# Experts' attention over fifteen head-query tiles in four units, with the division done in token rows

### What does this kernel compute?

```python
def _L1_ffn_ref(x, router_prob, norm_w, norm_b, q_w, q_b, k_w, k_b, v_w, v_b, o_w, o_b):
    ...                              # q, k, v of all tokens: (b, t, d), each expert from its first m columns
    q = q.reshape(b, t, h, dh).transpose(0, 2, 1, 3)       # t = 1024, h = 8 heads, dh = 32
    k = k.reshape(b, t, h, dh).transpose(0, 2, 1, 3)
    v = v.reshape(b, t, h, dh).transpose(0, 2, 1, 3)
    attn = jnp.einsum('bhqd,bhkd->bhqk', q, k) * scale
    attn = jax.nn.softmax(attn, axis=-1)
    attn_out = jnp.einsum('bhqk,bhkd->bhqd', attn, v)
    attn_out = attn_out.transpose(0, 2, 1, 3).reshape(b, t, d)
    for e in range(e_cnt):
        sl = slice(e * n, (e + 1) * n)
        m = d // 2 ** e
        xm = attn_out[:, sl, :m]
        out = jnp.einsum('bnm,om->bno', xm, o_w[:m, :m]) + o_b[:m]
        out = jnp.pad(out, ((0, 0), (0, 0), (0, d - m)))
        outs.append(out + x[:, sl, :])
    return jnp.concatenate(outs, axis=1)
```

### What was edited?

Of the 32 head-query tiles, only the 15 that an output reads are computed: head 0 for four experts, head 1 for three, heads 2 and 3 for two, heads 4 to 7 for expert 0 alone. They form four units with 512, 384, 2x256 and 4x128 query columns a key tile. Each of the 32 steps makes one key tile's scores of a unit and one exponential. Value products come once in two steps, for two key tiles; in a unit of one head, even and odd key tiles go to the two halves of the columns and are added by a product with a folded identity. The sums are turned to token rows, divided there by VectorE, and turned back by PE and copied by ScalarE before the output products. GpSimd no longer widens denominators, but issues the stacks of heads 4 to 7 (24 transfers, 6 a head) from its own queue, ahead of its last additions. The output products of experts 1 to 3 move behind the last value product, their three stores are one. The scores use two banks, and three once all maxima are taken (before, four in the last pair).

```diff
-class ExpertPairs:
-    PAIRS = HE // 2
-    PAIRS_OF_TILE = P // HDE // 2
+class ExpertUnits:
+    UNITS = ((0,), (1,), (2, 3), (4, 5, 6, 7))
+    STEPS = len(UNITS) * NT
+    VISITS = NT // 2
+    SIDE = 2 * HDE
+    LAG, TURN_LAG, BACK_LAG = 2, 3, 3
...
+    def __init__(self):
+        self.visit_at = {u * NT + 2 * v + 1 + self.LAG: (u, v) for u in range(len(self.UNITS)) for v in range(self.VISITS)}
+        self.turn_at = {(u + 1) * NT - 1 + self.LAG + self.TURN_LAG: u for u in range(len(self.UNITS) - 1)}
+        self.back_at = max(self.turn_at) + self.BACK_LAG
...
+    def queries(self, head):
+        return P * sum(D >> e > head * HDE for e in range(NE))
+    def width(self, u):
+        return self.queries(self.UNITS[u][0])
+    def cells(self, u):
+        return [(s, t) for s in range(len(self.UNITS[u])) for t in range(self.width(u) // P)]
+    def maxes(self, u):
+        return 2 * len(self.cells(u))
...
+        items, base = [], 0
+        for u in range(len(self.UNITS)):
+            items += [(base + r + (self.TURN_DELAY + 0.5 if u and r == self.maxes(u) else 0), u, r) for r in range(self.maxes(u) + 1)]
+            base += self.maxes(u) + 1
+        return [(u, r) for _, u, r in sorted(items)]
+    def items_by(self, n):
+        return min(len(self.stream()), self.maxes(0) + 1 + self.START + 3 * (n + 1) // 2)
...
-        HLe = [{n: sb_in(r3, f"split_e{f}_{n}", [P, own if n[0] == "q" else T], F32R) for n in ("qH", "qL", "kH", "kL")} for f in range(NF)]
-        q_e_slot = [sb_in(r3, f"q_e_slot{p}", [P, 2, own], F32R) for p in range(ExpertPairs.PAIRS)]
-        k_e_slot = [sb_in(r3, f"k_e_slot{p}", [P, 2, T], F32R) for p in range(ExpertPairs.PAIRS)]
-        probs_e = [sb_in(r3, f"probs_e{s}", [P, 2, own]) for s in range(ExpertPairs.PROBS)]
+        HLe = [{n: sb_in(r3, f"split_e{f}_{n}", [P, q_cols[f] if n[0] == "q" else T], F32R) for n in ("qH", "qL", "kH", "kL")} for f in range(NF)]
+        q_e = [sb_in(r3, f"q_e{u}", [P, len(heads), se.width(u)], F32R) for u, heads in enumerate(se.UNITS)]
+        k_e = [sb_in(r3, f"k_e{u}", [P, len(heads), T], F32R) for u, heads in enumerate(se.UNITS)]
+        probs_e = [sb_in(r3, f"probs_e{s}", [P, own]) for s in range(NT)]
...
+        osum_e = sb_in(r3, "osum_e", [P, own])
+        maxes_e = sb_in(r3, "maxes_e", [P, 2, 4 * NE])
...
+        def expert_stacks(queue, heads):
+            seen = set()
+            for h in heads:
+                u = next(u for u, members in enumerate(se.UNITS) if h in members)
+                s, f, row = se.UNITS[u].index(h), h * HDE // P, h * HDE % P
+                for level, made in (("H", e_high), ("L", e_low)):
+                    for name, parts, stack in (("k", se.K_PARTS, k_e[u]), ("q", se.Q_PARTS, q_e[u])):
+                        if (f, level, name) not in seen:
+                            queue.wait_ge(made.sem, made.at(E_PROJECTIONS.index((name, f)) + 1))
+                            seen.add((f, level, name))
+                        n = T if name == "k" else se.width(u)
+                        for i in (i for i, part in enumerate(parts) if part == level):
+                            e_stack_in[h].on(queue.dma_start(stack[i * HDE:(i + 1) * HDE, s, :].bitcast(F32), HLe[f][name + level][row:row + HDE, 0:n].bitcast(F32)))
...
-                def expert_stacks(p):
...
+                def expert_row(u):
+                    sp.wait_ge(e_max_taken.sem, e_max_taken.at(STREAM_E.index((u, se.maxes(u))) + 1))
+                    e_row_in[u].on(sp.dma_start(q_e[u][se.MAX_ROW:se.MAX_ROW + 1, :, :].rearrange("o s (t p) -> o (s t) p", p=P).bitcast(F32),
+                                                max_row_e[u % 2][0:len(se.cells(u)), :].bitcast(F32)))
+                expert_stacks(sp, (0, 1))
+                expert_row(0)
+                expert_stacks(sp, (2, 3))
+                for u in range(1, len(se.UNITS)):
+                    expert_row(u)
+                sp.wait_ge(branch_taken.sem, branch_taken.at(3 * NT // 2 + NE - 1))
+                sp.dma_start(out[1:NE].rearrange("e p d -> p e d"), x[:, :, :].rearrange("p (e r) d -> p e r d", r=2)[:, 1:NE, 0, :]).then_inc(stored, 16)
+                sp.wait_ge(branch_taken.sem, branch_taken.at(3 * NT // 2 + NE))
+                sp.dma_start(out[0], x[:, 0, :]).then_inc(stored, 16)
...
+                expert_stacks(pool, range(HE // 2, HE))
...
-                for p in range(se.PAIRS):
...
-                    e_recip_wide.on(pool.tensor_tensor(rden_wide_e[:].rearrange("p (n h r) -> p n h r", h=2, r=CS),
-                                                       rden_e[:].unsqueeze(2).unsqueeze(3).to_broadcast([P, 2 * NE, 2, CS]),
-                                                       ones[:].unsqueeze(1).unsqueeze(1).to_broadcast([P, 2 * NE, 2, CS]), ALU.mult))
...
-                def expert_copy_out(p):
...
+                def expert_copy_out(u):
+                    act.wait_ge(e_pv_done.sem, e_pv_done.at((u + 1) * se.VISITS))
...
+                    for i, s in enumerate(range(0, len(se.UNITS[u]), 2)):
+                        w = se.width(u)
+                        e_out_copied.on(act.activation(osum_e[:, i * w:(i + 1) * w], expert_sums(u, s), ACT.Identity))
+                def expert_back_out(f):
+                    act.wait_ge(e_back_ps.sem, e_back_ps.at(f + 1))
+                    e_attn_ready.on(act.activation(attn_e[f][:, :], BACK_E[:, 0:q_cols[f]], ACT.Identity))
+                for n in range(se.STEPS):
+                    u, kt = divmod(n, NT)
+                    act.wait_ge(e_score_ps.sem, e_score_ps.at(n + 1))
+                    if u:
+                        act.wait_ge(e_pv_done.sem, e_pv_done.at((u - 1) * se.VISITS + kt // 2 + 1))
+                    w = len(se.UNITS[u]) * se.width(u)
+                    e_exp_done.on(act.activation(probs_e[kt][:, 0:w], expert_bank(n)[1][:, 0:w], ACT.Exp))
+                    if n + 1 in se.turn_at:
+                        expert_copy_out(se.turn_at[n + 1])
+                expert_back_out(0)
+                expert_copy_out(len(se.UNITS) - 1)
+                expert_back_out(1)
...
-                def expert_invert(p):
...
-                def expert_norm(p, side):
...
+                def expert_norm(u):
+                    heads, tiles = se.UNITS[u], se.width(u) // P
+                    dve.wait_ge(e_turned.sem, e_turned.at(u + 1))
...
+                    cols = slice(heads[0] * HDE, (heads[-1] + 1) * HDE)
+                    if len(heads) == 1:
+                        parts = expert_turned(u)[:, 0:tiles * se.SIDE].rearrange("p (t a r) -> p t a r", a=2, r=HDE)
+                        kept, den = parts[:, :, u, :], parts[:, :, 1 - u, 0]
...
+                        to = attn_tok_e[:, 0:tiles, cols]
+                        scale = inverse.unsqueeze(2).to_broadcast([P, tiles, HDE])
...
+                    e_inverse.on(dve.reciprocal(inverse, den))
+                    dve.wait_ge(e_inverse.sem, e_inverse.at(u + 1))
+                    e_out_ready.on(dve.tensor_tensor(to, kept, scale, ALU.mult))
...
                 expert_split_low(3)
-                take_expert_items(se.ITEMS + se.START)
-                for p in range(se.PAIRS):
-                    for step in range(se.STEPS):
...
-                    expert_norm(se.PAIRS - 1, side)
+                take_expert_items(se.maxes(0) + 1 + se.START)
+                for n in range(se.STEPS):
+                    if n - 1 in se.turn_at:
+                        expert_norm(se.turn_at[n - 1])
+                    take_expert_items(se.items_by(n))
+                for n in range(NE - 1):
+                    add_expert(n)
+                expert_norm(len(se.UNITS) - 1)
                 add_expert(NE - 1)
...
                     a, b = (w[:, k, f * P:(f + 1) * P] for k in range(NF))
+                    if f:
+                        return [(slice(0, P), a, hT[:, 0, 0:P], True, False), (slice(0, P), b, hT[:, 1, 0:P], False, True)]
                     own_tiles = hT[:, 0, :].rearrange("p (e r t) -> p e r t", e=NE, r=2)[:, :, 0, :]
...
+                def expert_scores(n):
+                    u, kt = divmod(n, NT)
...
+                    for s in range(len(se.UNITS[u])):
+                        ins = mm(expert_bank(n)[1][:, s * se.width(u):(s + 1) * se.width(u)], k_e[u][0:se.MAX_ROW + 1, s, kt * P:(kt + 1) * P],
+                                 q_e[u][0:se.MAX_ROW + 1, s, :], True, True)
+                    e_score_ps.on(ins)
+                def expert_values(u, v):
+                    heads, w = se.UNITS[u], se.width(u)
+                    pe.wait_ge(e_exp_done.sem, e_exp_done.at(u * NT + 2 * v + 2))
...
+                    for kt in (2 * v, 2 * v + 1):
+                        for s, h in enumerate(heads):
+                            c = se.SIDE * (kt % 2 if len(heads) == 1 else s % 2)
+                            odd = HDE * (h % 2)
```

(134 more changed lines are left out.)

175 lines of the change are left out of this document (42 added, 133 removed).

### Where does the old version spend its time?

One profiled execution on the slowest core, in us unless ns is written; L12 is line 12 of the kernel. 1 busy time (PEld: TensorE's weight loads), 2 busy tenths in 40 slices (PEclk: granted clock), 3 DMA queues, 4 the chain that ended last, 5 costly groups with the idle time before them and its releaser, 6 DMA issues.

```text
span 564.2 us, 6592 instructions; the slowest of 8 cores (556.9 to 564.2 us)
## 1 busy us (share of the span) xinstructions
PE 497.0 (88%) x2144; PEld 274.2 (49%) x2144; DVE 397.4 (70%) x823; ACT 268.0 (47%) x470; POOL 191.2 (34%) x279
## 2 busy tenths in 40 slices
PE   0699999999999999999949988789985668899996
PEld 0565534544445555534536666555833554444432
DVE  2559899999988988823198989630794577876502
ACT  1211355666799877677612331423561042245552
POOL 3520133555567777775421000322012554000000
PEclk9999999999999999999979998799998778599998
DMA  6736140312203030050000000000003205512000
GB/s 183 253 52 101 21 149 6 53 20 38 41 17 57 1 62 16 1 206 0 1 0 2 0 2 0 0 1 0 2 0 100 48 1 126 126 33 52 1 27 12
DMA packets 15986, 25.59 MB, mean 45 GB/s; under 512 B 7712, under 2 KB 11328, under 8 KB 15696
## 3 DMA queue, kind: packets, MB, share of 16 engines
q1 hardware_dynamic: 15776, 25.08, 18.8%
q0 software_dynamic: 176, 0.10, 0.1%
HBM read 12.53 MB, written 1.57 MB: 25 GB/s over the span
## 4 chain that ended last, share of the span: by engine, by line
PE 69%; DVE 19%; issue 5%; DMA 3%; ACT 2%; POOL 1%; SPq 0%; POOLq 0%; DVEq 0%
PE psA L580 26%; PE psO L580 22%; PE psB L580 16%; DVE q_t L418 2%; DVE masked_sink L1120 2%; DVE maxes_e L1488 2%; DMA wmod<-in_wmod 2%; DVE max_clear L1123 2%; DVE mid L1318 1%; DMA yT<-u_scratch 1%; DVE sp_l L1422 1%; PE psA L1739 1%; PE psA L1636 1%; DVE stats L1235 1%; DVE x L1232 1%
## 5 line engine op out<-in xcount | busy, mean ns | idle before, releaser
L580 PE MATMUL psA<-k_slot,q_slot 96*128 96x512 f32 x256 | 107.9, 445 | 1.9 <-DVE max_all L1120 0.9
L926 ACT ACTIVATE probs<-psB 128x512 f32<-128x512 f32 x161 | 91.3, 600 | 35.8 <-PE psB L580 35.3
L1120 DVE CUSTOM_DVE_ANT_0 masked_sink<-psA,mask_qk,max_clear 128x512 bf16<-128x512 f32 x128 | 90.7, 743 | 0.2
L1123 DVE TENSOR_REDUCE max_clear<-psA 128x1 f32<-128x512 f32 x128 | 84.4, 684 | 9.0 <-PE psA L580 8.5
L580 PEld LDWEIGHTS psA<-k_slot,q_slot 96*128 96x128 f32 x256 | 47.5, 190 | 61.2 <-DVE max_all L1120 38.2
L580 PE MATMUL psO<-probs,v_mem 128*17 128x512 f32 x512 | 67.4, 598 | 0.9 <-POOL probs L783 0.9
L580 PE MATMUL psB<-q_slot,k_slot 97*128 97x512 f32 x161 | 64.1, 405 | 0.0
L926 ACT ACTIVATE probs<-psO 128x512 f32<-128x512 f32 x79 | 47.4, 600 | 17.7 <-PE psO L580 17.4
L782 POOL TENSOR_SCALAR probs<-probs 128x256 f32<-128x256 f32 x64 | 25.6, 401 | 79.0 <-ACT probs L926 78.8
L1036 ACT ACTIVATE probs_e<-psB 128x512 f32<-128x512 f32 x56 | 30.7, 595 | 44.4 <-PE psB L580 44.2
L1488 DVE TENSOR_REDUCE maxes_e<-psA 128x1 f32<-128x512 f32 x64 | 40.1, 683 | 15.7 <-PE psA L580 15.5
(11 more groups left out here) (280 smaller groups left out, 830.1 us busy)
## 6 DMA issues: line engine op xcount, KB each, us to landing
w_late<-in_w_late SPq DMA_DIRECT2D x1, 2816.0 KB, 12.0
k_slot<-split_kH SPq DMA_DIRECT2D x32, 64.0 KB, 2.4
q_slot<-split_qH SPq DMA_DIRECT2D x32, 64.0 KB, 2.4
k_e_slot<-split_e_kH SPq DMA_DIRECT2D x16, 128.0 KB, 2.3
wmod<-in_wmod SPq DMA_DIRECT2D x1, 1536.0 KB, 17.2
x<-in_x SPq DMA_DIRECT2D x4, 256.0 KB, 8.7
wmod<-in_wmod SPq DMA_DIRECT2D x1, 1024.0 KB, 13.8
k_slot<-split_kL SPq DMA_DIRECT2D x16, 64.0 KB, 2.5
```

Of the source, the lines that this page charges most:

```text
L580: return nc.tensor.matmul(o, l, r, start=first, stop=last, **kw)
L926: exp_done.on(act.activation(probs[group % 2][:, j, :], pair_bank(u)[1], ACT.Exp))
L1120: ins = dve.tensor_tensor_reduce(masked_sink[r % 2][:], item_bank(k), mask_qk[:, HALF - P - c:2 * HALF - P - c], 1.0, clear, ALU.add, ALU. ...
L1123: ins = dve.reduce_max(clear, item_bank(k), AX.X)
```

### How fast was the old version?

| what | value |
|---|---|
| median of five runs, lowest, highest | 565.91 us; 564.46, 582.82 |
| profiled execution: time, span of its slowest core | 566.34 us, 564.2 us |
| spans of the eight cores | 556.9 to 564.2 us |
| busy over the span | PE 88%, DVE 70%, ACT 47%, Pool 34% |
| chain that ended last | PE 69%, DVE 19%, issue 5%, DMA 3% |
| first experts' maximum product, first scores, last value product ends (core 0) | 472.4 us, 486.7 us, 555.4 us |
| score product, from one start to the next, 512 columns at the full clock | 0.24 us |
| four value instructions (one key tile, both heads) at the full clock | 1.08 us |
| one transfer of a stack, time on SP's queue | 0.6 us |
| the two transfers on Pool's queue (32 and 64 KB), issue to landing | 3.4 and 4.5 us |

### What did the forecast say?

PE's own work was taken to bound the stretch from 486.7 to 555.4 us; gains of 32.0, 4.8 less about 1, and about 1 us, minus 2 us for loads, gave 565.9 - 34.8 = 531 us, range 524 to 541 (8 in 10).

### Faster or slower?

Change in run time: -6.3%.

| what | before | after |
|---|---|---|
| median | 566.48 us (ten runs; 565.91 in the five of above) | 531.12 us (six runs) |
| lowest, highest | 564.46, 582.82 us | 529.00, 582.05 us |
| ratio of the runs, 95% interval | | 0.937, 0.934 to 0.940 |
| profiled execution: time, span of its slowest core | 566.34, 564.2 us | 529.0, 527.2 us |
| spans of the eight cores | 556.9 to 564.2 us | 522.2 to 527.2 us |

The change took 35.4 us off the median. Some executions of every kernel, nearly all of those of the experiments, ran with a lower granted clock on part of the cores and took longer, as the highest times show; the ratio is taken without them. The cores of one execution reach the changed part up to 7 us apart, so both traces are read from one event, the start of ScalarE's first rounding of the experts' keys (the first activation into split_e_kH).

What follows compares the result with a forecast made beforehand.

Steps and rivals of the forecast that it cites:

- PE bound: First scores to last value product: PE's own work sets it, 68.7 us scaled by 15/32 to 32.2 us.
- The additions to it: PE-bound stretch: narrow products, turns to token rows and back, low starting clock add about 4.5 us, making 36.7 us.
- the price and place of the loads: PE's waits for stacks of heads 2 and 3, and heads 4 to 7 from Pool's queue: 2 us charged.
- Ahead of the scores: Before the first scores, unit 0 needs 8 maxima instead of 16: 4.8 us gained, less about 1 us of waits.
- The end: Tail: Pool's widening, one turn, two multiplications go; a turn back, ACT copy, three additions come; about 1 us gained.
- The way to end slower: Pool's transfers not overlapping, 3.4 us each: last stack at 554 us, time 585 us; slower by over 0.3% given 0.02.

### Why was the prediction right?

**The time.** 531 us were forecast, 524 to 541; 531.1 were measured, ratio 0.937 with an interval of 0.934 to 0.940. The main cause is PE's work from the experts' first scores to their last value product (the long stretch): 17 of 32 head-query tiles are no longer computed there, and the stretch fell from 68.8 to 37.6 us, 31.2 of the 35.4 us gained.

**PE bound before and after.** The forecast read the stretch as PE's own work, since PE never idled in it while VectorE and ScalarE were busy for half, and scaled 68.7 us by 15/32 to 32.2. That held: with every score product made twice PE's busy time rose by 8.6 us and the stretch by 8.3, and with VectorE's maxima over half of the columns the stretch lost only 0.8 us. Both were tried on the changed kernel; for the one before its trace alone stands, with no idle time of PE in 68.8 us. That the rest of the change, its new form, gave the gain is out: in that form with all 32 tiles the part from ScalarE's first rounding of the experts' keys to the end took 107.7 us against 98.1 before and 63.2 as changed. Read so, skipping is worth 44.5 us and the form takes back 9.6, by its turns, by maxima that move in among the scores and by waits; in one core's trace the waits for stacks of queries and keys alone were 9.2 us against 2.1 before, so the loads from two queues are in that price. That trial had units of one head; how much a form with other units would pay was not tried.

**The additions to it.** 4.5 us were added for narrow products, turns and the low clock at the start, which made 36.7 us, and 2 us of waits for loads, 38.7 in all. 37.6 us were measured: PE was busy for 35.8, so the additions came to 3.6 us, and idle for 1.8, 1.4 us of it a wait for head 2. The narrow products are in the timeline of the changed kernel (start us, us):

```profile
510.50 1.11 PE L620 MATMUL psB<-q_e,k_e 97*128 97x128 f32 x8
511.54 1.08 PE L620 MATMUL psO<-probs_e,v_e 128*64 128x256 f32 x8
```

Eight score products of 128 columns, from the start of the first to that of the value products behind them, take 1.04 us, 0.13 each, and four of them stand for one of 512 columns at 0.24. The Trainium skill, in TensorE: Matmul & The Clock Gate under "Back-to-back issue gap", says that the spacing of products is set by the weight load and the product together and gives 81 ns for 128 columns and 131 for 512; the direction agrees, as a quarter of the columns costs more than a quarter of the time, and the sizes here, which decide for this kernel, are 0.13 and 0.24 us. Narrow value products cost nothing extra: from start to start a visit of sixteen 128-column instructions took 1.02 us where four of 512 columns took 1.01.

**The step that missed: the price and place of the loads.** The forecast charged 2 us, to waits for heads 2 and 3, which SP issues late, and for heads 4 to 7 from Pool's queue. Measured were 4.7 us, at heads 0, 1 and 2, and none at heads 4 to 7: the first maximum product came 1.8 us later after the first rounding (8.2 instead of 6.4), and PE then waited 1.5 us for head 1 and 1.4 us for head 2. (PE's waits for stacks rose by more, from 2.1 to 7.5 us, as it also had 0.6 us less work ahead of the first of them.) Pool's 24 transfers held its queue for 0.5 us each and were all issued in 12 us, in time for PE. What they did was to slow those of the other queue.

Head 0's last transfer, issued just behind Pool's first, took 3.9 us to land instead of 2.0, and the next six of SP, 0.6 us on its queue while alone, took 0.7 to 1.6 beside Pool's. With Pool's transfers issued 3.3 us later, behind its additions, the first product was back at 6.4 us, and PE then waited 6.3 us for head 2, the next one beside them: from the first rounding to the end it took 65.1 to 65.7 us instead of 63.2 on four cores, and 64.4 and 65.5 on two more.

With all loads in turn (heads 0 to 3 from SP, and heads 4 to 7 from Pool only behind them) the first product came at 6.4 us too, and the scores 3.9 us sooner than in the changed kernel, but waits for heads 4 to 7 took back 2.0 us: 61.1 us on two cores. On the other six the clock also fell to 0.50 for 3 to 10 us, and the slowest took 65.1 us, so that order made no faster kernel. All stacks from SP's queue alone, as before the change, were not tried.

The Trainium skill says in DMA: Bandwidth & Descriptors, under "Issuing engines are not separate DMA queues", that transfers of all issuing engines run on the same 16 DMA engines and interleave, so that a second issuer saves only issuing time. These runs agree, with a DMA share of 0.84 where it was 0.59 and the longer landing of head 0's last transfer; here the first issuer's own issuing got slower too.

**Ahead of the scores.** The forecast took VectorE's maxima as the pace there, and 4.8 us for eight fewer, less 1. The maxima did fall from 9.66 to 4.88 us, but the part from the first rounding to the first scores fell only from 20.6 to 18.9 us, 1.7 for 3.8. The reading was true of the kernel before and no longer of the changed one: with half-width maxima head 0's ended 1.5 us sooner and the wait for head 1's stack grew from 1.5 to 3.1 us. With the loads in turn the part took 15.0 us, 5.6 less than before, so it was the loads that kept the forecast gain back.

**The end.** 1 us was forecast, 2.1 measured (8.7 to 6.6 us). Waits for Pool's widening (1.4 us) and the two multiplications (1.5 us) became 0.6 us for one multiplication and 0.4 us for ScalarE's copy. The clock has a part in it too: 0.73 was granted over the end before and 0.96 after, and on a core of the changed kernel where it was 0.72 the end took 7.1 us, so some 0.5 us of the 2.1 are the clock's.

**The sum.** Forecast 32.0 + 3.8 + 1.0 - 2.0 = 34.8 us; measured 31.2 + 1.7 + 2.1 = 35.0. The time was so close by luck: the loads' larger cost fell into the part ahead of the scores, where 2 us less were gained than forecast, while the long stretch, with its wait, and the end each came out about 1 us better, and the three misses cancelled.

**The way to end slower** was that Pool's transfers would not overlap, each holding its queue for 3.4 us. They held it for 0.5 us, with 2.2 to 4.1 us to landing.

### What carries over to other kernels?

Where one engine has no idle time in a stretch and the others are half idle, work left out scales that stretch by its share of that engine's columns; add a few microseconds for narrow products with a weight load each. A stage that gets shorter meets its loads sooner: when half of the work goes and nearly all of the bytes stay, look next at the first loads, and not only at the last. Here a second queue slowed the first at once, so loads that are needed late should start after those that are needed first; but they must not start too late either. As far as these runs go, neither of the two other orders gave a faster kernel than the changed one: the better of them saved 2.1 us on two cores of eight and lost 1.6 us on the slowest. So read an experiment on all cores, and not on the best of them.

### What did the runs show of the hardware?

- A transfer of 32 partitions from Pool's queue held that queue for 0.49 to 0.50 us (the first one 0.60), less than SP's 0.54 to 0.60. Alone, with all loads in turn, Pool's landed in 1.7 to 2.5 us, as SP's did in 1.8 to 2.4.
- Beside each other both got slower to land: in the changed kernel 2.9 to 4.1 us for Pool's and 3.7 to 5.4 us for SP's, with the DMA share at 0.84 over that stretch.
- SP's time on its own queue for one transfer is not fixed: 0.6 us alone, and 0.7 to 1.6 us beside Pool's transfers, while Pool's own stayed at 0.5. One of the 48 took 1.9 us in the kernel before, with none of Pool's under way.
